# Four engines' step loops of a graph network kernel written out straight

## The chip, the cores and the metric

The kernel runs on one core of one Trainium2 chip. The metric is device time in microseconds (us) of one execution. A core has five engines with programs of their own: TensorE (PE, with weight loads listed as PEld), VectorE (DVE), ScalarE (ACT), GpSimd (POOL) and SyncE (SP). They meet through semaphores, and 16 DMA engines move data between memory (HBM) and the on-chip buffers.

## What is computed

The reference takes 100000 node rows of 128 floats and 50000 edges sorted by destination. It is a two-layer graph attention network, added to its input, followed by one attention block over the same edges with a feed-forward part and a gate over all nodes:

```python
h = jnp.maximum(_layernorm(x, axis=-1), 0.0)
x = x + _L0_gnn_ref(h, edge_index, ...)      # two GATv2 layers with self loops, relu after each
h = jnp.maximum(_layernorm(x, axis=-1), 0.0)
x = x + _L1_gnn_ref(h, edge_index, ...)
...
# in _L1_gnn_ref
xi = jax.nn.relu(Q[dst] + K[src] + s_concat @ WS.T)
logits = xi @ w_a
...
z = jnp.zeros_like(x).at[dst].add(alpha[:, None] * v_mix) * (1.0 + gate)
y = x + z
ffn = jax.nn.gelu(_layernorm(y, ...) @ ffn_w1.T + ffn_b1, approximate=False) @ ffn_w2.T + ffn_b2
y2 = y + ffn
s = sigmoid(relu(mean(y2, axis=0) @ se_w1.T + se_b1) @ se_w2.T + se_b2)
return y2 * s
```

## The kernel before

The program is six stages, one after the other, each with its own buffers and semaphores and a wait of all engines behind it. A **step** is the unit of work of a stage: 512 node rows (196 steps, NG) or 4 groups of 128 edges (98 steps, NB).

- **rows** (L2235 to L2381, 196 steps): loads 512 rows of x, normalises them (VectorE L2306, L85 to L95, L2315), runs the two layers on nodes alone (TensorE L2333 to L2354, ScalarE L2364 to L2379) and stores three tables. SyncE issues all of it: X in (L2259), tab_xx out (L2265), tab_h and tab_x out (L2272).
- **first and second attention layer** (98 steps each): GpSimd gathers rows of both ends of the edges (L225), TensorE projects, ScalarE and VectorE do the softmax, and the sums over sorted destinations run as scans. GpSimd also writes rows (L849) in the second.
- **edge** (L1247 to L1600, 98 steps): GpSimd gathers both rows of each edge. ScalarE carries, in this order in a step, the roots (L1362, L1364), the centring of the gathered rows (L1370, eight instructions), the scaling (L1377, eight), the affine rows (L1334, L1335), the exponentials (L1346), xi (L1340), the gate (L1352 to L1356) and the weighing (L1387, four).
- **feed-forward** (196 steps): VectorE normalises, TensorE multiplies up and down (L1745, L1751), ScalarE applies gelu, GpSimd takes inverse roots and adds up the total.
- **output** (196 steps): SyncE loads two tables (L1817, L1818), VectorE forms the result in two instructions (L1867, L1869), ScalarE issues the store.

What orders the work on each engine is `run_steps` (L41). It is given a list of parts with a lag each. In turn n it emits the part for step n - lag, for each part in the list. VectorE's calls carry `loop=False`: its program is written out for every step. The other engines' calls are in three pieces. The first `head` turns are straight, then a hardware loop runs `unroll` turns in its body, then the last turns are straight again:

```python
    deepest = max(lag for lag, _ in stages)
    head = -(-deepest // unroll) * unroll + unroll
    turns = max(0, (count - 1 - head) // unroll)
    ...
    if turns == 0 or not loop:
        for n in range(count + deepest):
            straight(n)
        return
    ...
    with eng.Fori(0, turns) as i:      # L60
```

`unroll` is 8 in the rows stage on SyncE and TensorE, DEEP (8) in the attention layers and the edge stage where it is given, and SLOTS (4) elsewhere. In the loop body a semaphore's wait value and a DMA's address depend on the turn, so they are held in registers. Register instructions are issued ahead of the work, and a compare and branch stands at the body's end.

Of the kernel before, what the change touches and what calls it, by code (L numbers as in the profile page):

```python
# [24 lines left out]
SLOTS = 4  # L25
# [202 lines left out]
def gat_first(nc, k, src_t, dst_t, rows_t, Wl, Wr, attc, brow):  # L228
# [7 lines left out]
    T, NB, N, E = k.T, k.NB, k.N, k.E  # L236
# [3 lines left out]
    DEEP = 2 * SLOTS  # L240
    out_t = rows_t[0:N, :]
    used = []
    with ExitStack() as ctx, ExitStack() as blocks:
# [87 lines left out]
        @block.sync  # L331
        def _(sp):
            def load_index(st):

                need(sp, gat[st.slot], 16 * gathers * st.k)
                stand_alone(sp, loads_passed)
                sp.dma_start(IB[:, st.slot], in_rows[:, steps(st), :]).then_inc(idx_in[st.slot], 16)

            def load_flags(st):
                need(sp, args_steps, (st.m - 7) * K_ARGS)  # L340
                stand_alone(sp, loads_passed)
                need(sp, counted, (st.m - 7) * B)
# [12 lines left out]

            def keep_x(st):
                sp.wait_ge(gat[st.slot], 16 * gathers * (st.k + 1))
                sp.dma_start(xe_rows[:, steps(st), :], XD[:, st.slot, :, P:2 * P]).then_inc(xe[st.slot], 16)

            def store_raw(st):  # L360
                sp.wait_ge(counted, (st.m + 1) * B)
                stand_alone(sp, loads_passed)
                sp.dma_start(raw_rows[:, steps(st), :], raw[:, st.slot]).then_inc(raw_out[st.slot], 16)

            def store_rows(st):
                sp.wait_ge(main_steps, (st.m + 1) * K_MAIN)
                stand_alone(sp, loads_passed)
                sp.dma_start(rows_to[:, steps(st), :], O[:, st.slot]).then_inc(dr_out[st.slot], 16)
                sp.dma_start(st_rows[:, steps(st), :], ST[:, st.wslot].rearrange("p t h c -> p t (h c)")).then_inc(st_out[st.wslot], 16)

            sp.wait_ge(zero_made, 1)
            run_steps(sp, NB, [(0, load_index), (1, load_flags), (1, load_row), (4, keep_x), (4, clear_z), (6, store_raw), (10, store_rows)], DEEP)
            for s in range(SLOTS):
                sp.wait_ge(raw_out[s], 16 * ((NB - 1 - s) // SLOTS + 1))
            sp.dma_start(found[:, :, :], raw_rows).then_inc(found_in, 16)
            sp.wait_ge(place_steps, K_PLACE)
            sp.dma_start(place_rows, place[:, :, :]).then_inc(place_out, 16)
            for s in range(SLOTS):
                sp.wait_ge(dr_out[s], 16 * ((NB - 1 - s) // SLOTS + 1))
            sp.wait_ge(ends_in, 32)  # L380
            sp.dma_start(rows_to[:, T - 1, :], ends[:, 0], allow_slow_non_contiguous=True).then_inc(ends_out, 16)
            sp.wait_ge(ends_out, 16)
            sp.wait_ge(place_out, 16)
            sp.wait_ge(clr, 16 * NB)
            for s in range(SLOTS):
                sp.wait_ge(xe[s], 16 * ((NB - 1 - s) // SLOTS + 1))

        @block.gpsimd
        def _(pool):
# [16 lines left out]

            run_steps(pool, NB, [(0, fetch)])
            for s in range(DEEP):
# [15 lines left out]
        def _(pe):  # L424
# [46 lines left out]

            run_steps(pe, NB, [(3, project), (3, look(0)), (2, turn), (3, look(1)), (4, logits), (3, look(2)), (5, values), (3, look(3))], DEEP)
            join_pe(pe)

        @block.scalar
        def _(act):
# [34 lines left out]

            run_steps(act, NB, [(3, fifth), (3, count(0)), (2, relu_rows), (3, count(1)), (3, count(2)), (5, exps), (3, count(3))], DEEP)
            join_act(act)
# [159 lines left out]
def gat_second(nc, k, src_t, out_t, res_t, Wl, Wr, attc, brow):  # L673
# [17 lines left out]
    with ExitStack() as ctx, ExitStack() as blocks:  # L691
# [93 lines left out]
        def _(sp):  # L785
# [31 lines left out]

            run_steps(sp, NB, [(0, load_index), (1, load_flags), (1, load_old), (6, load_x), (7, load_out), (10, store_rows)], DEEP)
            for s in range(SLOTS):
# [8 lines left out]
        def _(pool):  # L828
# [22 lines left out]

            run_steps(pool, NB, [(0, fetch), (7, write_rows)])
            pool.wait_ge(head_clear, 3)
# [18 lines left out]
        def _(pe):  # L872
# [49 lines left out]
            pe.wait_ge(att_ready, 1)  # L922
            run_steps(pe, NB, [(3, project), (2, turn), (4, logits), (5, values)], DEEP)
            join_pe(pe)

        @block.scalar
        def _(act):
# [30 lines left out]
            act.activation(straight_att[:, :], pU[:, 0:3 * H], ACT.Copy, scale=0.2).then_inc(att_ready, 1)  # L958
            run_steps(act, NB, [(5, exps), (3, bend), (2, relu_rows), (0, mask)], DEEP)
            join_act(act)  # L960
# [154 lines left out]
def edge_attention(nc, k):  # L1115
# [16 lines left out]
    with ExitStack() as ctx, ExitStack() as blocks:  # L1132
# [84 lines left out]
        @block.sync  # L1217
        def _(sp):
            def load_index(st):
                need(sp, gat[st.slot], 16 * B * st.k)  # L1220
                stand_alone(sp, loads_passed)
                sp.dma_start(IB[:, st.slot], in_rows[:, steps(st), 0]).then_inc(idx_in[st.slot], 16)

            def load_old(st):

                need(sp, tr_done, st.m - 7)
                stand_alone(sp, loads_passed)
                sp.dma_start(XX[:, st.wslot, B:R], rows_from[:, steps(st), :]).then_inc(old_in[st.wslot], 16)
# [21 lines left out]
            run_steps(sp, NB, [(0, load_index), (3, load_old), (3, load_inner), (10, load_offset), (13, load_out), (15, store_state)], DEEP)  # L1250

        @block.gpsimd
        def _(pool):
# [18 lines left out]

            run_steps(pool, NB, [(0, fetch), (13, write_rows)], DEEP)
            for s in range(DEEP):
# [8 lines left out]
        def _(pe):  # L1283
# [37 lines left out]

            run_steps(pe, NB, [(9, logits), (7, turn), (8, project), (9, values)], DEEP)
            join_pe(pe)

        @block.scalar
        def _(act):
# [280 lines left out]
def ffn_pass(nc, k):  # L1607
# [6 lines left out]
    with ExitStack() as ctx, ExitStack() as blocks:  # L1614
# [27 lines left out]
        def _(sp):  # L1642
# [10 lines left out]

            run_steps(sp, NG, [(0, load), (6, store)])
            for s in range(SLOTS):
# [3 lines left out]
        def _(pool):  # L1659
# [19 lines left out]
            pool.wait_ge(total_init, 1)  # L1679
            run_steps(pool, NG, [(1, rsqrt2), (0, rsqrt1), (6, add_rows)])  # L1680

# [50 lines left out]
        def _(pe):  # L1732
# [27 lines left out]

            run_steps(pe, NG, [(4, down), (2, turn), (3, up), (4, turn_back)])
            pe.wait_ge(sum_done, NG)
# [5 lines left out]
        def _(act):  # L1768
# [15 lines left out]

            run_steps(act, NG, [(4, down_bias), (2, affine), (3, gelu)])

# [4 lines left out]
def squeeze_and_out(nc, k):  # L1791
# [3 lines left out]
    with ExitStack() as ctx, ExitStack() as blocks:  # L1795
# [18 lines left out]
        def _(sp):  # L1814
# [4 lines left out]

            run_steps(sp, NG, [(0, load)])  # L1820

# [9 lines left out]
        def _(act):  # L1831
# [12 lines left out]

            run_steps(act, NG, [(0, store)])
            for s in range(SLOTS):
# [34 lines left out]
def build(nc, N, E, a):  # L1881
# [38 lines left out]
    with whole:  # L1920
# [310 lines left out]
        with ExitStack() as ctx, ExitStack() as blocks:  # L2231
# [23 lines left out]
            def _(sp):  # L2255
# [25 lines left out]
                run_steps(sp, NG, [(0, load), (3, store_xx), (6, store(h1N_ready, H1N, h1_t, h1_out)),  # L2281
                                   (8, store(x1_ready, X1, x1_t, x1_out))], 2 * SLOTS)
                sp.wait_ge(tables_out, 144)
# [5 lines left out]
            def _(pool):  # L2289
# [4 lines left out]

                run_steps(pool, NG, [(0, rsqrt)])

# [31 lines left out]
            def _(pe):  # L2328
# [27 lines left out]

                run_steps(pe, NG, [(0, turn_x), (3, turn_h2), (1, layer1), (2, layer2)], 2 * SLOTS)

            @block.scalar
            def _(act):  # L2360
# [19 lines left out]

                run_steps(act, NG, [(0, relu_x), (1, relu_h1), (2, relu_h2), (2, copy_h1)])  # L2381

# [47 lines left out]
```

## Time and profile before

| | us |
|---|---|
| three runs | 6230.59, 6237.34, 6241.92 |
| median | 6237.34 |
| profiled execution | 6232.09 |
| its span | 6230.3 |
| rows stage, 88 to 785 | 697 |
| first attention layer, 850 to 1935 | 1085 |
| second attention layer, 2004 to 3035 | 1031 |
| edge stage, 3166 to 4216 | 1050 |
| feed-forward stage, 4285 to 5831 | 1546 |
| output stage, 5844 to 6230 | 386 |

The stages' limits are read from the stretches in which each runs, since the whole span mixes them. The rest of the span, 435 us, is the setup and the work between stages. Over the span TensorE is busy 84%, VectorE 83%, ScalarE 55% and GpSimd 54%.
### The profile page before, as it was taken

How to read it: one execution, taken by the hardware profiler on the slowest of the kernel's cores; microseconds unless marked ns; L12 is line 12 of the kernel's file. 1: busy time of each engine (PE TensorE's matmuls, PEld its weight loads, DVE VectorE, ACT ScalarE, POOL GpSimd, SP SyncE). 2: the span in 40 equal slices, each digit the busy share in tenths (PEclk: the TensorE clock that was granted, in tenths of full speed). 3: DMA queues.
4: the chain of work that ended last, by engine and by line, in shares of the span. 5: the costliest groups of instructions: out<-in, count | busy, mean ns of one | idle time of the engine just before them, and what ended most of it. 6: DMA issues, size and time to landing. Idle time of an engine off the chain costs nothing. (4 is left out here: it accounts for less than half of the span.)

```text
span 6230.3 us, 112811 instructions
## 1 busy us (share of the span) xinstructions
PE 5227.2 (84%) x24185; PEld 3418.6 (55%) x24185; DVE 5162.5 (83%) x22411; ACT 3447.8 (55%) x8453; POOL 3345.0 (54%) x3183
## 2 busy tenths in 40 slices
PE   4999979999996999999578888886999999999400
PEld 2555556666664888888456665663444444444200
DVE  5999947777775888888688888877999999999676
ACT  3666656666663333333199999993555555555200
POOL 1222267777772777777567777763444444444100
PEclk8999989999997888888688888898999999999755
DMA  5999967766663444444233333322322323223699
GB/s 204 369 364 364 368 187 219 217 214 213 210 213 104 141 144 141 138 142 141 88 83 90 88 89 86 89 70 84 101 98 99 101 97 101 98 100 101 225 401 392
DMA packets 781599, 1055.02 MB, mean 169 GB/s; under 512 B 230869, under 2 KB 387196, under 8 KB 781260
## 3 DMA queue, kind: packets, MB, share of 16 engines
q1 hardware_dynamic: 670956, 835.86, 39.8%
q0 software_dynamic: 82080, 164.62, 9.5%
q10 hardware_dynamic: 28224, 51.39, 2.2%
q14 instruction: 293, 2.40, 0.1%
q8 instruction: 46, 0.75, 0.1%
HBM read 494.48 MB, written 573.46 MB: 171 GB/s over the span
## 5 line engine op out<-in xcount | busy, mean ns | idle before, releaser
L1745 PE MATMUL f_pH<-f_hT,F1T 128*128 128x512 f32 x1568 | 706.5, 593 | 0.0
L1751 PE MATMUL f_pF<-f_GT,F2T 128*128 128x512 f32 x1568 | 705.3, 592 | 0.0
L1666 POOL TENSOR_TENSOR f_r<-f_vu,half 128x4 f32<-128x4 f32 x196 | 199.3, 1017 | 758.1 <-DVE f_vu L95 758.1
L507 ACT ACTIVATE g_signs<-g_pF,g_FB 128x392 f32<-128x392 f32 x784 | 454.0, 586 | 254.5 <-PE g_pF L469 250.5
L1778 ACT ACTIVATE f_GT<-f_pH,fb 128x512 f32<-128x512 f32 x784 | 539.0, 687 | 100.8 <-PE f_pH L1745 97.7
L225 POOL DMA_INDIRECT e_XX<-tab_x,e_IB x392 | 432.5, 1103 | 160.8 <-issue 132.3
L2293 POOL TENSOR_TENSOR rstd<-vpe,half 128x4 f32<-128x4 f32 x196 | 204.6, 1044 | 564.5 <-DVE vpe L95 564.5
L1270 POOL DMA_INDIRECT tab_z<-e_O,e_OB x392 | 402.0, 1025 | 150.0 <-issue 147.9
L849 POOL DMA_INDIRECT tab_x<-g_O,g_OB x392 | 408.7, 1043 | 136.5 <-issue 132.0
L1783 ACT ACTIVATE f_fT<-f_pF,c_ffn_b 128x512 f32<-128x512 f32 x196 | 134.8, 688 | 627.5 <-PE f_pF L1751 627.5
L225 POOL DMA_INDIRECT g_XS<-tab_xx,g_IB x392 | 402.1, 1026 | 142.7 <-issue 122.1
L225 POOL DMA_INDIRECT g_XS<-tab_h,g_IB x392 | 412.8, 1053 | 121.9 <-issue 114.9
L225 POOL DMA_INDIRECT g_XD<-tab_xx,g_IB x392 | 409.2, 1044 | 124.1 <-issue 121.9
L1745 PEld LDWEIGHTS f_pH<-f_hT,F1T 128*128 128x128 f32 x1568 | 283.3, 191 | 282.4 <-issue 282.4
L1751 PEld LDWEIGHTS f_pF<-f_GT,F2T 128*128 128x128 f32 x1568 | 282.7, 190 | 281.7 <-issue 281.7
L469 PE MATMUL g_pF<-row_steps,g_begun 128*128 128x393 f32 x784 | 353.1, 533 | 87.7 <-ACT g_raw L509 87.7
L938 ACT ACTIVATE g_ST<-g_MH 128x16 f32<-128x16 f32 x98 | 22.8, 233 | 707.9 <-DVE g_A L1024 707.9
L1377 ACT ACTIVATE e_XX<-e_XX,e_nmr,e_Y 128x128 f32<-128x128 f32 x784 | 310.8, 479 | 0.1
L1701 DVE TENSOR_SCALAR f_X<-f_X,f_mean 128x128 f32<-128x128 f32 x784 | 288.5, 427 | 1.6 <-POOL f_r L1662 1.2
L1662 POOL TENSOR_TENSOR f_r<-f_vpe,half 128x4 f32<-128x4 f32 x196 | 204.9, 1046 | 157.9 <-DVE f_vpe L95 157.9
L1319 PE MATMUL e_pL<-c_w_a,e_xiT 128*128 128x1 f32 x784 | 121.6, 276 | 174.4 <-ACT e_xiT L1340 174.0
L1676 POOL TENSOR_TENSOR f_total<-f_total,f_O 128x512 f32<-128x512 f32 x195 | 247.9, 1272 | 10.6 <-DVE f_O L1724 10.5
(476 smaller groups left out, 16069.8 us busy)
## 6 DMA issues: line engine op xcount, KB each, us to landing
tab_xx<-X SPq DMA_DIRECT2D x196, 512.0 KB, 4.8
tab_st<-g_ST SPq DMA_DIRECT2D x196, 272.0 KB, 3.1
X<-in_x SPq DMA_DIRECT2D x196, 256.0 KB, 4.6
tab_h<-H1N SPq DMA_DIRECT2D x196, 256.0 KB, 4.6
tab_x<-X SPq DMA_DIRECT2D x196, 256.0 KB, 4.8
tab_z<-g_zero SPq DMA_DIRECT2D x98, 512.0 KB
f_X<-tab_x SPq DMA_DIRECT2D x196, 256.0 KB, 2.7
f_Z<-tab_z SPq DMA_DIRECT2D x196, 256.0 KB, 3.0
```

Of the source, the lines that this page charges most:

```text
L225: return pool.indirect_dma_start(to, None, table, bass.IndirectOffsetOnAxis(index, 0), bounds_check=last_row, oob_is_err=False)
L469: nc.tensor.matmul(pF[0:EP, 0:T + 1], begun[:, st.slot, t * EP:(t + 1) * EP], k.steps_of[:, :], start=True, stop=True).then_inc(looked, 1)
L507: act.activation(signs[:, i], pF[0:EP, 0:T], ACT.Sign, bias=FB[:, st.wslot, t, 2 + i:3 + i], scale=-1.0, accum_out=raw[:, st.slot, t, i:i ...
L849: pool.indirect_dma_start(out_t, bass.IndirectOffsetOnAxis(OB[:, st.slot, t:t + 1], 0), O[:, st.slot, t], None, bounds_check=last_row, oob ...
L1270: pool.indirect_dma_start(k.z_t[0:N, :], bass.IndirectOffsetOnAxis(OB[:, st.slot, t:t + 1], 0), O[:, st.slot, t], None, bounds_check=last_ ...
L1377: last = act.activation(XX[:, st.wslot, i], XX[:, st.wslot, i], ACT.Identity, bias=nmr[:, st.wslot, i:i + 1], scale=Y[:, st.wslot, R + i:R ...
L1662: pool.tensor_tensor(r1[:, st.slot], vpe[:, st.slot], k.half[:, 0:J], ALU.pow).then_inc(r1_in, 1)
L1676: pool.tensor_tensor(total[:, :, :], total[:, :, :], rows, ALU.add).then_inc(sum_done, 1)
L1701: c.put(v.tensor_scalar(X[:, s, j], X[:, s, j], mean[:, s, j:j + 1], 0.0, ALU.subtract, ALU.max))
L1745: nc.tensor.matmul(pH[c][:, :], k.F1T[:, c], hT[:, st.slot % 2], start=True, stop=True).then_inc(up_done, 1)
L1751: last = nc.tensor.matmul(pF[:, :], k.F2T[:, c], GT[:, st.slot % 2, c], start=c == 0, stop=c == 3)
L1778: act.activation(GT[:, st.slot % 2, c], pH[c][:, :], ACT.Gelu, bias=k.fb1[:, c:c + 1]).then_inc(gelu_ready, 1)
```

## The change

Every call of `run_steps` that did not have it gets `loop=False`: 22 in all, six each of ScalarE and SyncE, five each of GpSimd and TensorE. Nothing else is edited. Each engine executes the same work in the same order with the same waits. The register instructions and the branches are gone, wait values and addresses are constants, and the program text is longer.

```diff
@@ in the first attention layer
-            run_steps(sp, NB, [(0, load_index), (1, load_flags), (1, load_row), (4, keep_x), (4, clear_z), (6, store_raw), (10, store_rows)], DEEP)
+            run_steps(sp, NB, [(0, load_index), (1, load_flags), (1, load_row), (4, keep_x), (4, clear_z), (6, store_raw), (10, store_rows)], DEEP, loop=False)
...
@@ in the edge stage
-            run_steps(act, NB, [(4, roots), (2, centre_rows), (6, scale_rows), (7, affine_rows), (10, exps), (8, relu_xi), (8, gate), (10, weigh)], DEEP)
+            run_steps(act, NB, [(4, roots), (2, centre_rows), (6, scale_rows), (7, affine_rows), (10, exps), (8, relu_xi), (8, gate), (10, weigh)], DEEP, loop=False)
...
@@ in the output stage
-            run_steps(sp, NG, [(0, load)])
+            run_steps(sp, NG, [(0, load)], loop=False)
...
@@ in the rows stage
-                run_steps(pe, NG, [(0, turn_x), (3, turn_h2), (1, layer1), (2, layer2)], 2 * SLOTS)
+                run_steps(pe, NG, [(0, turn_x), (3, turn_h2), (1, layer1), (2, layer2)], 2 * SLOTS, loop=False)
```

The program text of TensorE has 2184 rows before and 7982 after, that of ScalarE 1369 and 4740, that of SyncE 1273 and 3887. A row is an instruction, or several equal ones in a line.

On ScalarE, at the end of the edge stage's loop before (e_GE is the gate, e_Wt the weighed rows, e_Y the roots, e_XX the gathered rows):

```order
1126 L1352 ACTIVATE e_GE<-e_pG 128x512
1127 L1353 ISA
1128 L1354 ACTIVATE e_GE<-e_GE,ones 128x512
1129 L1355 REGISTER_ALU
1130 L1356 ACTIVATE e_GE<-e_GE 128x512
1131 L1387 ACTIVATE e_Wt<-e_pV,e_Wt 128x128 x4
1132 L60 REGISTER_ALU
1133 L60 COMPARE_AND_BRANCH
1134 L1362 ACTIVATE e_Y<-e_V 128x16
```

and after, at one of the same places between two steps:

```order
3214 L1352 ACTIVATE e_GE<-e_pG 128x512
3215 L1354 ACTIVATE e_GE<-e_GE,ones 128x512
3216 L1356 ACTIVATE e_GE<-e_GE 128x512
3217 L1387 ACTIVATE e_Wt<-e_pV,e_Wt 128x128 x4
3218 L1362 ACTIVATE e_Y<-e_V 128x16
```

The work stands in the same order; the counter's update, the branch and the register instructions between are gone.

On SyncE, where the rows stage's loop begins before:

```order
94 L60 UNCONDITIONAL_BRANCH
95 L60 ISA
96 L77 ISA
97 L2259 ISA
98 L2259 DMA X<-in_x 128x4x128
99 L2262 REGISTER_ALU
100 L2265 ISA
101 L2265 DMA tab_xx<-X 128x1024
102 L2269 REGISTER_ALU
103 L2272 ISA
104 L2272 DMA tab_h<-H1N 128x512
```

and in the same place after:

```order
94 L2259 DMA X<-in_x 128x4x128
95 L2265 DMA tab_xx<-X 128x1024
96 L2272 DMA tab_h<-H1N 128x512
97 L2272 DMA tab_x<-X 128x512
98 L2259 DMA X<-in_x 128x4x128
```

A step is four DMA issues in both; after, nothing stands between them but their waits.

On TensorE, where the rows stage's loop begins before (pT, pM and pN are its accumulators):

```order
90 L2347 MATMUL pN<-ident,h1T 128x128 x4
91 L60 UNCONDITIONAL_BRANCH
92 L60 ISA
93 L77 REGISTER_ALU
94 L2333 MATMUL pT<-ident,X 128x128 x4
95 L2351 REGISTER_ALU
96 L77 REGISTER_ALU
97 L2354 MATMUL pN<-ident,h2T 128x128 x4
```

and after:

```order
90 L2347 MATMUL pN<-ident,h1T 128x128 x4
91 L2333 MATMUL pT<-ident,X 128x128 x4
92 L2354 MATMUL pN<-ident,h2T 128x128 x4
93 L2339 MATMUL pM<-h0T,W1l 128x512
94 L2344 MATMUL pM<-h1T,W2l 128x512
```

The five groups of matmuls of a step follow each other in the same order, now written out for all 196 steps instead of eight in a loop.

## Rows read from the trace of the kernel before

**Rows 1.** Stages: length, busy us (instructions) of PE, PEld, DVE, ACT, POOL; clock, DMA share, GB/s.

```profile
88.00:785.00 697.00, 662.06 (x3114) 387.04 (x3113) 640.01 (x3063) 468.62 (x779) 199.46 (x191) 1.00 1.00 362
...
850.00:1935.00 1085.00, 998.80 (x5184) 722.13 (x5183) 848.74 (x2891) 707.00 (x2482) 769.80 (x743) 0.95 0.67 207
...
2004.00:3035.00 1031.00, 1028.66 (x5988) 859.51 (x5987) 860.48 (x3075) 327.01 (x948) 791.50 (x755) 0.82 0.47 140
...
3166.00:4216.00 1050.00, 876.69 (x4762) 640.24 (x4762) 888.40 (x5350) 1025.55 (x2789) 773.21 (x724) 0.88 0.31 85
...
4285.00:5831.00 1546.00, 1540.66 (x4677) 730.63 (x4675) 1463.61 (x6738) 814.50 (x1169) 639.70 (x580) 1.00 0.29 98
...
5844.00:6230.00 386.00, 0.00 (x0) 0.00 (x0) 270.44 (x392) 0.00 (x0) 0.00 (x0) 0.50 1.04 397
```

**Rows 2.** Waits in the edge stage: engine, line, waited for, us, times, longest.

```profile
DVE e_eps L1453 <- ACT e_XX L1370: 104.6, 79, 2.8
...
ACT e_Y L1362 <- issue: 10.4, 8, 1.5
```

**Rows 3.** ScalarE's timeline at a loop wrap of the edge stage: start, length, idle before.

```profile
3493.38 0.21 ACT L1362 ACTIVATE e_Y<-e_V 128x16 f32<-128x16 f32 x1 [1.22 <-issue]
```

**Rows 4.** Edge stage: eight steps of straight head, and one turn of ScalarE's loop.

```profile
3200.00:3288.56 88.56, 73.56 (x402) 54.31 (x402) 77.96 (x474) 87.79 (x241) 67.66 (x65) 0.88 0.33 90
...
3400.50:3490.80 90.30, 75.26 (x408) 55.31 (x408) 77.94 (x474) 88.00 (x241) 68.28 (x64) 0.88 0.31 87
```

**Rows 5.** TensorE's branches of line L60 over the span: count, ns min/median/max.

```profile
L60 PEldq COMPARE_BRANCH  x97: 76/208/233, 161.7 to 5767.7; - x97
```

**Rows 6.** Stretches of straight head and of loop in the two attention layers.

```profile
870.00:958.00 88.00, 81.52 (x427) 58.65 (x426) 69.49 (x238) 57.99 (x205) 68.08 (x66) 0.96 0.71 219
...
1700.00:1788.00 88.00, 81.19 (x426) 59.55 (x425) 67.51 (x229) 58.09 (x203) 64.75 (x63) 0.94 0.70 217
2100.00:2185.30 85.30, 85.30 (x499) 71.31 (x498) 71.64 (x257) 27.53 (x81) 66.06 (x64) 0.82 0.49 143
...
2600.00:2685.30 85.30, 85.30 (x498) 71.40 (x497) 71.56 (x257) 27.60 (x80) 66.09 (x64) 0.82 0.47 142
```

**Rows 7.** DMA queues, rows stage: first 88 to 132, then 152 to 775; packets, MB, share.

```profile
q8 instruction: 2, 0.03, 0.4%
q14 instruction: 4, 0.03, 0.2%
...
q14 instruction: 26, 0.21, 0.1%
```

**Rows 8.** DMA queues, code pieces alone: 125.5 to 127, then 150 to 152.5.

```profile
q8 instruction: 1, 0.02, 6.1%
...
q8 instruction: 1, 0.02, 3.5%
q14 instruction: 1, 0.01, 0.8%
```

**Rows 9.** Rows stage: VectorE's timeline after the code pieces, its wait for X, SyncE's issue.

```profile
131.59 0.87 DVE L2306 BATCH_NORM_STATS2 bn<-X 128x6 f32<-128x128 f32 x4 [0.63 <-DMA X<-in_x]
...
154.24 0.87 DVE L2306 BATCH_NORM_STATS2 bn<-X 128x6 f32<-128x128 f32 x4 [1.48 <-DMA X<-in_x]
...
157.67 0.86 DVE L2306 BATCH_NORM_STATS2 bn<-X 128x6 f32<-128x128 f32 x4
...
DVE bn L2306 <- DMA X<-in_x: 20.4, 52, 1.5
...
L2259 SPq DMA_DIRECT2D X<-in_x x189: 545/854/1220, 90.3 to 765.7; - x189
```

**Rows 10.** Output stage: SyncE's rows of L1817, and what VectorE waits for.

```profile
L1817 SPq DMA_DIRECT2D o_X<-tab_x x192: 328/333/351, 5845.0 to 6218.7; - x192
L1817 SPq FUSED_REGOPS  x188: 55/55/55, 5844.9 to 6211.0; - x188
...
DVE o_O L1867 <- DMA o_Y<-tab_y: 106.0, 187, 1.2
```

More of the change, by code:

```diff
@@ L405, in fetch @@
                     gather(pool, XD[:, s, t], dst_t, IB[:, s, t, 1:2], last_row).then_inc(gat[s], 16)
-            run_steps(pool, NB, [(0, fetch)])
+            run_steps(pool, NB, [(0, fetch)], loop=False)
             for s in range(DEEP):
@@ L470, in look @@
                 return one
-            run_steps(pe, NB, [(3, project), (3, look(0)), (2, turn), (3, look(1)), (4, logits), (3, look(2)), (5, values), (3, look(3))], DEEP)
+            run_steps(pe, NB, [(3, project), (3, look(0)), (2, turn), (3, look(1)), (4, logits), (3, look(2)), (5, values), (3, look(3))], DEEP, loop=False)
             join_pe(pe)
@@ L510, in count @@
                 return one
-            run_steps(act, NB, [(3, fifth), (3, count(0)), (2, relu_rows), (3, count(1)), (3, count(2)), (5, exps), (3, count(3))], DEEP)
+            run_steps(act, NB, [(3, fifth), (3, count(0)), (2, relu_rows), (3, count(1)), (3, count(2)), (5, exps), (3, count(3))], DEEP, loop=False)
             join_act(act)
@@ L816, in store_rows @@
                 sp.dma_start(st_rows[:, steps(st), :], ST[:, st.wslot].rearrange("p t h c -> p t (h c)")).then_inc(st_out[st.wslot], 16)
[L818 removed]
+            run_steps(sp, NB, [(0, load_index), (1, load_flags), (1, load_old), (6, load_x), (7, load_out), (10, store_rows)], DEEP, loop=False)
             for s in range(SLOTS):
@@ L850, in write_rows @@
                                             bounds_check=last_row, oob_is_err=False).then_inc(rows_out[st.slot], 16)
-            run_steps(pool, NB, [(0, fetch), (7, write_rows)])
+            run_steps(pool, NB, [(0, fetch), (7, write_rows)], loop=False)
             pool.wait_ge(head_clear, 3)
@@ L922, in _ @@
             pe.wait_ge(att_ready, 1)
-            run_steps(pe, NB, [(3, project), (2, turn), (4, logits), (5, values)], DEEP)
+            run_steps(pe, NB, [(3, project), (2, turn), (4, logits), (5, values)], DEEP, loop=False)
             join_pe(pe)
@@ L958, in _ @@
             act.activation(straight_att[:, :], pU[:, 0:3 * H], ACT.Copy, scale=0.2).then_inc(att_ready, 1)
-            run_steps(act, NB, [(5, exps), (3, bend), (2, relu_rows), (0, mask)], DEEP)
+            run_steps(act, NB, [(5, exps), (3, bend), (2, relu_rows), (0, mask)], DEEP, loop=False)
             join_act(act)
@@ L1248, in store_state @@
                 sp.dma_start(st_rows[:, steps(st), :], ST[:, st.wslot]).then_inc(st_out[st.wslot], 16)
-            run_steps(sp, NB, [(0, load_index), (3, load_old), (3, load_inner), (10, load_offset), (13, load_out), (15, store_state)], DEEP)
+            run_steps(sp, NB, [(0, load_index), (3, load_old), (3, load_inner), (10, load_offset), (13, load_out), (15, store_state)], DEEP, loop=False)
         @block.gpsimd
@@ L1271, in write_rows @@
                                             bounds_check=last_row, oob_is_err=False).then_inc(rows_out[st.slot], 16)
-            run_steps(pool, NB, [(0, fetch), (13, write_rows)], DEEP)
+            run_steps(pool, NB, [(0, fetch), (13, write_rows)], DEEP, loop=False)
             for s in range(DEEP):
@@ L1320, in logits @@
                 last.then_inc(lg_done, 1)
-            run_steps(pe, NB, [(9, logits), (7, turn), (8, project), (9, values)], DEEP)
+            run_steps(pe, NB, [(9, logits), (7, turn), (8, project), (9, values)], DEEP, loop=False)
             join_pe(pe)
@@ L1652, in store @@
                 sp.dma_start(k.rows_of(k.y2_t, st), O[:, st.slot]).then_inc(y2_out[st.slot], 16)
-            run_steps(sp, NG, [(0, load), (6, store)])
+            run_steps(sp, NG, [(0, load), (6, store)], loop=False)
             for s in range(SLOTS):
@@ L1679, in _ @@
             pool.wait_ge(total_init, 1)
-            run_steps(pool, NG, [(1, rsqrt2), (0, rsqrt1), (6, add_rows)])
+            run_steps(pool, NG, [(1, rsqrt2), (0, rsqrt1), (6, add_rows)], loop=False)
         @block.vector
@@ L1759, in turn_back @@
                 last.then_inc(back_done, 1)
-            run_steps(pe, NG, [(4, down), (2, turn), (3, up), (4, turn_back)])
+            run_steps(pe, NG, [(4, down), (2, turn), (3, up), (4, turn_back)], loop=False)
             pe.wait_ge(sum_done, NG)
@@ L1783, in down_bias @@
                 act.activation(fT[:, st.slot % 2], pF[:, :], ACT.Identity, bias=k.col["ffn_b2"][:, :]).then_inc(fT_ready, 1)
-            run_steps(act, NG, [(4, down_bias), (2, affine), (3, gelu)])
+            run_steps(act, NG, [(4, down_bias), (2, affine), (3, gelu)], loop=False)
         blocks.close()
@@ L1843, in store @@
                 act.dma_start(k.rows_of(k.a["out"], st), O[:, st.slot]).then_inc(rows_out[st.slot], 16)
-            run_steps(act, NG, [(0, store)])
+            run_steps(act, NG, [(0, store)], loop=False)
             for s in range(SLOTS):
@@ L2281, in _ @@
                 run_steps(sp, NG, [(0, load), (3, store_xx), (6, store(h1N_ready, H1N, h1_t, h1_out)),
-                                   (8, store(x1_ready, X1, x1_t, x1_out))], 2 * SLOTS)
+                                   (8, store(x1_ready, X1, x1_t, x1_out))], 2 * SLOTS, loop=False)
                 sp.wait_ge(tables_out, 144)
@@ L2293, in rsqrt @@
                     pool.tensor_tensor(rstd[:, st.slot], vpe[:, st.slot], half[:, 0:J], ALU.pow).then_inc(rstd_ready, 1)
-                run_steps(pool, NG, [(0, rsqrt)])
+                run_steps(pool, NG, [(0, rsqrt)], loop=False)
             @block.vector
@@ L2379, in relu_h2 @@
                     act.activation(h2T[:, st.slot % 2], pM2[:, :], ACT.Relu, bias=col["b2"][:, :]).then_inc(h2T_ready, 1)
-                run_steps(act, NG, [(0, relu_x), (1, relu_h1), (2, relu_h2), (2, copy_h1)])
+                run_steps(act, NG, [(0, relu_x), (1, relu_h1), (2, relu_h2), (2, copy_h1)], loop=False)
             blocks.close()
```

## The prediction

> **What bounds the kernel now.** I read the table of the stages first [rows 1], then what waits in each. The profiled execution took 6232.09 us, of which 6230.3 are its span; the median of the three runs shown is 6237.34, so a change worked out on the profile is carried over to that median as a difference. 0.2% of it is 12.5 us, about what a measurement of this kernel can tell from no change; "faster" below means under 6224.9, "slower" over 6249.8.
>
> The program is six stages with a wait of all engines between them, and each has another limit. The rows stage (88 to 785) keeps the DMA engines at a share of 1.00 and moves 362 GB/s, with VectorE at 640 of 697 us close behind. In the second attention layer (2004 to 3035) TensorE is busy for 1028.7 of 1031 us. In the edge stage (3166 to 4216) it is ScalarE, 1025.6 of 1050. In the feed-forward stage TensorE has 1540.7 of 1546 and VectorE 1463.6. The output stage is DMA alone, 1.04 at 397 GB/s. The first attention layer (850 to 1935) has no single full engine; TensorE is nearest, 998.8 of 1085. So taking loops away can pay only where the looping engine is the one that is full, and it can cost where the DMA engines are.
>
> **Edge stage: the gain.** VectorE waits here for ScalarE's centring (L1370) for 104.6 us, and ScalarE itself waits for almost nothing: 10.4 us in eight gaps ahead of L1362, put down to "issue" [rows 2]. Those gaps are the loop. ScalarE's loop is eight steps long, L1387 is the last work of a turn and L1362 the first of the next, and the timeline of one wrap shows 1.22 us of idle between them [rows 3]. The windows show that this is on the path. A straight piece of eight steps takes 88.56 us with 241 instructions; a turn measured from branch to branch has the same 241 and takes 90.30 [rows 4]. The difference, 1.74 us, is more than the gap alone, and may hold some of the noise of a window's ends. Eight wraps are taken. By the idle time the gain is 10.4 us, by this window 8 x 1.74 = 13.9. I take **-11.5 us** between them, nearer to the idle time, which counts all eight. Nothing else becomes late next within the 1.2 us: VectorE has 888 of 1050 us and TensorE 877. I read the gap as the engine waiting for the code of the loop's start. [...]
>
> **The other ScalarE, GpSimd and TensorE loops outside the rows stage: nothing.** The head of each program is already straight today, so the trace holds both forms side by side. In the second layer, 85.30 us of straight head have 499 matmuls on TensorE and 85.30 us of loop 498 [rows 6]; in the first layer 88 us have 427 and 426 [rows 6]. The wraps are covered by work queued in TensorE, and the straight form brings nothing and costs nothing. For the feed-forward stage I have no such pair and go by these two. One matmul in 500 is 0.2%, over the 1085 + 1031 + 1546 us of the three stages 7 us either way; these are the bounds, and I take 0. If that cover is gone, TensorE's branches of 208 ns [rows 5], 97 in the whole program, are worth at most 20 us.
>
> **Rows stage: the loss.** Straight code is not free where the DMA engines are full, because the code itself comes by DMA. In 44 us of straight head TensorE fetched two pieces of code (q8, 16 KB each) and the other engines four (q14, 8 KB); in the 623 us of loop that follow TensorE fetched none and the others 26 [rows 7]. A further TensorE piece came at 151 us [rows 8], so straight TensorE code asks for one about every 25 us, or 623 / 25 = 25 more over what is now loop. The other engines go from 26 to at most 4 x 623 / 44 = 57, so 31 more; VectorE's, straight already, are in both.
>
 Every load and store of this stage is spread over all engines and its semaphore waits for the last, so one late engine makes the load late. That is what VectorE shows: after the fetch at 126 it waits 0.63 us for X, after the pair at 151 it waits 1.48 us, where all its 52 waits for X together are 20.4 us, 0.39 each [rows 9]. After the second one the next step starts 3.43 us later, against a mean step of 697 / 196 = 3.56, so a little is regained, 0.13 us a step, and part of each wait may come back before the next fetch seven steps on.
>
> Bounds for a TensorE piece are 0 (all regained) and 1.40 us (all kept), and I take the wait after the lone fetch, 0.63. For an 8 KB piece they are 0 and 0.32; I take 0.14, the same share of its time. The sum is 25 x 0.63 + 31 x 0.14 = 15.8 + 4.3 = **+20 us**, with ends at 0 and 25 x 1.40 + 31 x 0.32 = 45. [...]
>
> What the loop takes off in this stage is SyncE's register work ahead of each load, and SyncE's issue of X takes 854 ns there and 333 in the output stage [rows 9, 10]: it is held back by full queues, and what it saves starts a DMA earlier into a queue that is full. I take 0.
>
> **Output stage.** SyncE drops 188 register operations of 55 ns [rows 10], 10.3 us if each lay on the path. VectorE waits 106.0 us for loads that the DMA engines cannot bring sooner at a share of 1.04 [rows 1, 10], so I take 0 of it. Against it stand some more code pieces, of which this stage has little: 4 x 0.32 = 1.3. **+1 us**.
>
> **Sum:** -11.5 + 20 + 1 = +9.5 us; 6232.1 becomes 6241.6 in a profile, and 6237.3 becomes **6247** as a median. Within 0.2%, on the slow side.
>
> **Rivals.**
> 1. Code fetches cost nothing on the path: rows 0, out 0, edge -11.5, so 6226, just inside the bound. For it: the 0.13 us a step that VectorE regains would give back 0.9 us in seven steps. Against: the DMA share of 1.00, and two waits out of two after a TensorE fetch.
> 2. Fetches paid in full (slower): each delay adds to the next since no DMA engine has spare time in the rows stage, +45 there, so 6237 - 11.5 + 45 + 1 = 6272. It decides from 0.72 us per TensorE piece (the 8 KB ones in proportion): 25 x 0.72 + 31 x 0.16 + 1 - 11.5 = 12.5. For it: 1.48 us of wait after the pair. Against: it asks for nothing to be regained.
> 3. Gains beyond the edge stage: fetches hidden and SyncE's register work in the output stage on the path after all, -11.5 - 10.3, so 6216. For it: SyncE is waited for through the loads there. Against: the DMA share.
> 4. The change does not take the stall away: straight ScalarE code in the edge stage stops at its own code boundaries as often as the loop at its wraps. Then +21, so 6258. Against: its straight head runs through 241 instructions in 88.56 us without such a gap [rows 4].
>
> **How the numbers follow.** My forecast, with a price of 0.35 to 0.72 us per TensorE piece, gives 6238 to 6250, all within the bound: 0.36. Rival 1 and what lies between it and the forecast has 0.18, half of it faster than 6224.9 by the spread of the small terms (-7 in the layers). Rival 2, every price above 0.72, has 0.30, rival 3 0.11, rival 4 0.05. Faster: 0.11 + 0.09 = 0.20. Slower: 0.30 + 0.05 = 0.35. Same: 0.36 + 0.09 = 0.45. Range: 6219 to 6270, from between rivals 3 and 1 up to nearly the full price of rival 2; the layers' +7 lies inside it.
>
> **What would show it.** ScalarE's idle time ahead of L1362 in the edge stage gone, and the stage 11 us shorter: the gain. Some 29 TensorE code pieces in the rows stage instead of 4, the mean step at about 3.67 us instead of 3.56, VectorE's wait for X near 40 us instead of 20: the loss and its mechanism. If the fetches are there and the wait for X is not longer, rival 1; if that wait grows by over 40 us, rival 2. TensorE's instructions per stretch in the two attention layers and the feed-forward stage as before. The prediction is wrong in kind if a stage that is neither rows nor edge moves by over 8 us, for example if the first layer's steps fall into another rhythm.

## The result

The changed kernel takes 6223.65 us (median of 20 runs, 6216.76 to 6235.13), the kernel before 6231.89 (20 runs). The ratio is 0.9986, with a 95% interval of 0.998 to 0.9992: 8.2 us, or 0.14%, faster. That is inside the 0.2% that the prediction called the same, but it is clear of the noise and on the other side: 9.5 us slower was forecast. The forecast of 6247 started from 6237.34, the median of three runs; over 20 runs the kernel before is at 6231.89, so 5.4 of the 23 us between forecast and measurement lie in the start and not in the change. One run of the kernel before took 9505.65 us, a slow one, and does not count in the ratio. The profiled execution took 6226.38 us, its span is 6224.6.

The stages of the changed kernel, each from its first to its last work (length, then busy us and instructions of PE, PEld, DVE, ACT and POOL, the clock, the DMA share and GB/s):

```profile
88.30:787.80 699.50, 662.07 (x3112) 386.61 (x3111) 638.02 (x3060) 464.79 (x777) 199.75 (x191) 1.00 1.00 362
...
855.60:1940.90 1085.30, 999.70 (x5176) 723.09 (x5175) 848.30 (x2890) 706.51 (x2479) 771.87 (x742) 0.95 0.67 208
...
2008.20:3040.70 1032.50, 1030.18 (x5994) 860.03 (x5993) 860.15 (x3076) 327.16 (x949) 793.80 (x756) 0.82 0.47 141
...
3171.60:4209.80 1038.20, 872.41 (x4762) 639.50 (x4762) 888.38 (x5354) 1024.55 (x2791) 762.97 (x724) 0.89 0.31 87
...
4279.90:5825.80 1545.90, 1542.47 (x4676) 730.59 (x4674) 1462.58 (x6733) 808.82 (x1170) 640.29 (x580) 1.00 0.29 98
...
5838.40:6224.60 386.20, 0.00 (x0) 0.00 (x0) 270.32 (x391) 0.00 (x0) 0.00 (x0) 0.50 1.04 396
```

Against [rows 1], five of the six stages are where they were put. The edge stage went from 1050 to 1038. The two attention layers (1085, 1032), the feed-forward stage (1546) and the output stage (386) stand within 2 us. The rows stage is the one that was mis-sized: 699.5 us, against 697 before, where 717 was forecast.

In the edge stage the gap of [rows 3] is gone. The timeline of ScalarE at the same place between two steps has no idle time ahead of L1362, which now starts before the last L1387 has ended:

```profile
3406.61 1.13 ACT L1387 ACTIVATE e_Wt<-e_pV,e_Wt 128x128 f32<-128x128 f32 x4
3407.61 0.23 ACT L1362 ACTIVATE e_Y<-e_V 128x16 f32<-128x16 f32 x1
```

In the rows stage TensorE's code pieces came nearly as predicted (29), the other engines' fewer (19 more, where 31 were forecast). The DMA queues from 88 to 785 us (packets, MB, share of 16 engines) have 27 TensorE pieces where there were 4, and 51 of the other engines where there were 32; first the kernel before, then the changed one:

```profile
q14 instruction: 32, 0.26, 0.1%
q8 instruction: 4, 0.07, 0.0%
...
q8 instruction: 27, 0.44, 0.2%
q14 instruction: 51, 0.42, 0.2%
```

But VectorE's wait for X in that stage (us, times, longest) hardly grew, from 20.4 [rows 9] to 26.3, where 40 were expected:

```profile
DVE bn L2306 <- DMA X<-in_x: 26.3, 50, 2.3
```

And SyncE's issue of X (count, ns min/median/max) takes longer, 1024 ns at the median against 854 [rows 9]:

```profile
L2259 SPq DMA_DIRECT2D X<-in_x x189: 546/1024/1599, 89.9 to 766.4; - x189
```

So either the pieces cost nothing on the path (rival 1), or they did cost and something else in the same stage paid for them. SyncE is the suspect for the second, since its program changed there too. The experiments separate the two.

### The profile page after: what moved, and what is told of

The parts are those of the page before. It is cut to its first block and busy times, and to the rows that moved or that the text cites. A ratio compares the mean times of both kernels' runs of the same rounds, so it can differ in the third digit from the quotient of the medians.

```text
span 6224.6 us, 98973 instructions
## 1 busy us (share of the span) xinstructions
PE 5230.9 (84%) x24185; PEld 3420.1 (55%) x24185; DVE 5159.8 (83%) x22411; ACT 3437.9 (55%) x8453; POOL 3340.7 (54%) x3183
## 5 line engine op out<-in xcount | busy, mean ns | idle before, releaser
L1676 POOL TENSOR_TENSOR f_total<-f_total,f_O 128x512 f32<-128x512 f32 x195 | 248.2, 1273 | 10.6 <-DVE f_O L1724 10.5
```

What stands on the lines that cost most here:

```text
L1676: pool.tensor_tensor(total[:, :, :], total[:, :, :], rows, ALU.add).then_inc(sum_done, 1)
```

## Experiments

Each kernel below is the kernel before with some of the 22 calls changed, or the changed kernel with one put back. Differences are of medians against the kernel before, timed in the same session; the stage is the window from ScalarE's first to its last L2379.

| kernel | rows stage, us | wait for X, us | kernel against before, us | ratio, 95% interval |
|---|---|---|---|---|
| before | 696.3 | 20.4 | | |
| TensorE straight in rows | 714.6 | 40.3 | +14.6 | 1.0024 (1.0014 to 1.0034) |
| SyncE straight in rows | 689.6 | 12.1 | -5.3 | 0.9991 (0.9982 to 1.0) |
| TensorE and SyncE straight in rows | 702.4 | 29.4 | +2.1 | 1.0003 (0.9994 to 1.0012) |
| all four straight in rows | 698.0 | 24.7 | -2.8 | 0.9991 (0.9983 to 1.0) |
| changed, but TensorE looped in rows | 692.1 | 16.0 | -18.2 | 0.9972 (0.9962 to 0.9981) |
| changed, but rows all looped | 697.0 | 20.0 | -10.6 | 0.9982 (0.9973 to 0.999) |
| changed | 699.5 | 26.3 | -8.2 | 0.9986 (0.998 to 0.9992) |

Five executions in which the rows stage is wholly looped have it at 696.3 to 698.7 us, so a difference of 4 us in a stage is seen and one of 2 is not. The differences below are taken against 696.3, the shortest of the five; against the longest a gain is 2.4 us larger and a loss 2.4 us smaller.

### Parts of the change alone

**TensorE alone in the rows stage.**

```diff
-                run_steps(pe, NG, [(0, turn_x), (3, turn_h2), (1, layer1), (2, layer2)], 2 * SLOTS)
+                run_steps(pe, NG, [(0, turn_x), (3, turn_h2), (1, layer1), (2, layer2)], 2 * SLOTS, loop=False)
```

> The kernel before with one line changed: TensorE written straight in the rows stage alone. TensorE code pieces in the rows stage go from 4 to about 27, everything else stays looped. Theory A (a piece delays one DMA engine, VectorE waits once, and the steps that follow run at their floor and win it back): rows stage 697 to 701 us, kernel within 4 us of before, the steps right after a piece at about 3.30 us. Theory B (the pieces do cost their 0.63 us each, and something else in the rows stage, SyncE's shorter program, paid for it in the changed kernel): rows stage 710 to 716 us, kernel +14 us.

It was theory B. The stage's window, then the code pieces, then the wait, in three views:

```profile
87.60:802.20 714.60, 665.92 (x3113) 390.72 (x3112) 638.60 (x3063) 465.72 (x778) 199.33 (x191) 0.99 0.98 354
```

```profile
q8 instruction: 27, 0.44, 0.3%
q14 instruction: 32, 0.26, 0.1%
```

```profile
DVE bn L2306 <- DMA X<-in_x: 40.3, 51, 2.7
```

The same number of waits (51, before 52) is twice as long. VectorE's busy time is as before (638.6, before 640.0), and the bytes moved per second fell from 362 to 354. 23 more pieces cost 18.3 us of stage, 0.80 us each (0.69 against the longest looped stage), and the wait for X grew by about as much, 19.9. By the start times of the pieces and of L2306 in the trace, some 32 of those 40 us of wait lie within 6 us after a TensorE piece, a window that covers under a quarter of the stage.

The landings in the trace show how the wait comes about. Each of the 196 loads of X lands in 16 counts on its semaphore, as each of the 588 stores does (16 DMA engines, 16 counts), and L2306 starts 0.02 us after the last of them at every wait for X. 12 of the stage's waits are over 1 us. All 12 end within 6 us after a TensorE piece has started, and in each the sixteenth count came 0.80 to 2.39 us behind the fifteenth, against 0.21 us at the median of the stage's loads. Their first fifteen counts lay within 0.80 to 1.63 us, against 0.98 at the median. So in the long waits one count of sixteen stands apart. Each piece is a single packet, of 0.92 to 2.06 us.

**All four engines straight in the rows stage.**

```diff
-                                   (8, store(x1_ready, X1, x1_t, x1_out))], 2 * SLOTS)
+                                   (8, store(x1_ready, X1, x1_t, x1_out))], 2 * SLOTS, loop=False)
...
-                run_steps(pool, NG, [(0, rsqrt)])
+                run_steps(pool, NG, [(0, rsqrt)], loop=False)
...
-                run_steps(pe, NG, [(0, turn_x), (3, turn_h2), (1, layer1), (2, layer2)], 2 * SLOTS)
+                run_steps(pe, NG, [(0, turn_x), (3, turn_h2), (1, layer1), (2, layer2)], 2 * SLOTS, loop=False)
...
-                run_steps(act, NG, [(0, relu_x), (1, relu_h1), (2, relu_h2), (2, copy_h1)])
+                run_steps(act, NG, [(0, relu_x), (1, relu_h1), (2, relu_h2), (2, copy_h1)], loop=False)
```

> The kernel before with the four looping engines straight in the rows stage alone. Theory A (pieces won back): rows stage 697 to 701 us, kernel +0 to +4 us. Theory B (pieces paid for by SyncE): the same 699.5 as in the changed kernel, while the run with TensorE alone is 10 us or more longer. Both agree here; the two runs together tell.

698.0 us of stage with the same 27 pieces: the other three engines' straight programs give back 16.6 of TensorE's 18.3 us. Rival 1 falls here, since the pieces are not free.

**ScalarE alone in the edge stage.**

```diff
-            run_steps(act, NB, [(4, roots), (2, centre_rows), (6, scale_rows), (7, affine_rows), (10, exps), (8, relu_xi), (8, gate), (10, weigh)], DEEP)
+            run_steps(act, NB, [(4, roots), (2, centre_rows), (6, scale_rows), (7, affine_rows), (10, exps), (8, relu_xi), (8, gate), (10, weigh)], DEEP, loop=False)
```

> The kernel before with one line changed: ScalarE straight in the edge stage alone. If the whole gain is the eight wraps of ScalarE: edge stage 1050 to 1038 us, kernel -11 to -12 us, the same as or a little more than the changed kernel's -8. If the gain needs the other engines straight too (GpSimd, SyncE): less than -6 us.

The edge stage takes 1037.5 us and the kernel is 11.9 us shorter. The whole gain of that stage is this one line; the other engines' loops there cost nothing.

**The changed kernel with the rows stage looped.**

```diff
-                run_steps(pe, NG, [(0, turn_x), (3, turn_h2), (1, layer1), (2, layer2)], 2 * SLOTS, loop=False)
+                run_steps(pe, NG, [(0, turn_x), (3, turn_h2), (1, layer1), (2, layer2)], 2 * SLOTS)
...
```

> The changed kernel with the rows stage's four programs put back into loops. Theory A: rows stage back to 697, kernel 0 to 4 us shorter than the changed one, so -8 to -12 against before. Theory B says the same here unless SyncE's shorter program gained more than the pieces cost, in which case it is longer than the changed kernel.

697.0 us of rows stage, -10.6 against before. This is the edge stage's gain again, and the other stages' straight programs add nothing to it.

### Which engine pays

**SyncE alone in the rows stage**, and **TensorE and SyncE**: the first line pair of the diff of all four, and the first with the third line pair.

> The kernel before with SyncE alone written straight in the rows stage. TensorE alone straight cost 14.6 us, all four together cost nothing, so one of the other three pays 15 to 18 us back. Theory C (SyncE's register work, some 330 ns a step, sat on the path of the loads and is gone whatever TensorE does): rows stage 697 to about 680 us, kernel -15 us. Theory D (SyncE ahead only keeps more loads queued, which hides a code piece but gives nothing where there is none): rows stage 693 to 698, kernel within 4 us.

> The kernel before with TensorE and SyncE straight in the rows stage. If SyncE is the one that pays, by C or by D: rows stage 696 to 701 us, kernel 0 to -3 us, as with all four. If ScalarE or GpSimd pays: rows stage 710 to 716, kernel +12 to +15 as with TensorE alone.

SyncE alone, first the stage's window, then VectorE's and SyncE's own waits:

```profile
88.70:778.30 689.60, 662.17 (x3112) 386.63 (x3111) 640.76 (x3057) 469.03 (x777) 199.49 (x191) 1.00 1.01 366
```

```profile
DVE bn L2306 <- DMA X<-in_x: 12.1, 37, 1.1
...
SPq L2259 <- DVE X L2322: 29.4, 30, 1.3
```

With TensorE:

```profile
87.60:790.00 702.40, 663.19 (x3112) 388.39 (x3111) 638.21 (x3063) 465.41 (x778) 199.34 (x191) 1.00 1.00 360
```

```profile
DVE bn L2306 <- DMA X<-in_x: 29.4, 46, 2.6
```

Neither C (-17 us of stage) nor D (none) fits, and TensorE with SyncE, at 702.4, lies just above the 696 to 701 that was expected if SyncE pays. SyncE is worth 6.7 us of stage where TensorE is looped and 12.2 where TensorE is straight (714.6 to 702.4). The kernel's ratio with SyncE alone reaches up to 1.0, so the first of these rests on the stage, which is 689.6 us here and 691.4 in the best version below, whose rows stage is the same. So it saves something in any case, and it hides part of the pieces besides: a piece costs 0.80 us beside a looped SyncE and 12.8 / 23 = 0.56 beside a straight one. Beside the straight programs of all the others it is 7.4 / 23 = 0.32 (699.5 less 692.1, the last row of the table less the third from below). What changed for SyncE stands in its own wait: before its loads the buffer (VectorE's L2322) now holds it for 29.4 us in the whole stage, where in the kernel before it was 3.5:

```profile
SPq L2259 <- DVE X L2322: 3.5, 4, 1.2
```

It comes so far ahead that it waits for room. ScalarE's and GpSimd's straight programs moved the stage by -4.4 us with TensorE straight (702.4 to 698.0) and by +2.5 with it looped (689.6 to 692.1). These have opposite signs and are near the spread, so they are left open.

**Where SyncE's time goes.** SyncE's timelines (start, length, operation) show a step of four DMA issues. Before, in the loop:

```profile
300.13 0.83 SPq L2272 DMA_DIRECT2D tab_x<-X  x1
301.22 0.91 SPq L2259 DMA_DIRECT2D X<-in_x  x1
302.31 0.80 SPq L2265 DMA_DIRECT2D tab_xx<-X  x1
303.30 0.34 SPq L2272 DMA_DIRECT2D tab_h<-H1N  x1
303.74 1.04 SPq L2272 DMA_DIRECT2D tab_x<-X  x1
```

and in the changed kernel:

```profile
300.25 0.83 SPq L2272 DMA_DIRECT2D tab_x<-X  x1
301.18 1.02 SPq L2259 DMA_DIRECT2D X<-in_x  x1
302.29 1.04 SPq L2265 DMA_DIRECT2D tab_xx<-X  x1
303.38 0.45 SPq L2272 DMA_DIRECT2D tab_h<-H1N  x1
303.87 1.04 SPq L2272 DMA_DIRECT2D tab_x<-X  x1
```

Between the end of one issue and the start of the next lie 0.26, 0.18, 0.19 and 0.10 us before, and 0.10, 0.09, 0.05 and 0.04 after: 0.45 us less in this step. Over the steps from 160 to 760 us the medians of these four gaps add up to 0.74 us before and 0.23 after. The issues themselves grew longer (for X 854 to 1024 ns at the median). When X is issued, 1.5 MB or more of SyncE's transfers are under way 173 times of 196, where before it was 94 times. In the kernel before, after the first four, an issue of X took 0.54 to 0.56 us with 0.75 to 1.0 MB under way and 0.83 to 0.89 with 1.25 to 1.5 MB. That fuller queues hold the issues back is the reading, which no run isolates: at 1.5 MB itself an issue also takes longer in the changed kernel, 1.03 us against 0.89. Of 0.45 x 176 looped steps = 79 us of SyncE's time, 7 to 12 reach the stage.

**The same time put back.** Four waits that are always met, ahead of each DMA issue of SyncE's straight program, in the changed kernel with TensorE's rows stage looped (the third pair of the diff of all four, undone):

```diff
+                def pad(sp, st):
+                    if st.m >= 8:
+                        for _ in range(4):
+                            sp.wait_ge(xn_ready, 1)
...
+                    pad(sp, st)
                     sp.dma_start(X[:, st.wslot, :, P:2 * P], rows_of(a["x"], st)).then_inc(x_in[st.wslot], 16)
```

> The changed kernel with TensorE's rows stage alone put back into its loop. Theory C: rows stage 680 to 684 us, kernel 15 us shorter than the changed one, -23 to -27 against before. Theory D: rows stage 694 to 698, 0 to 4 us shorter than the changed one.

> The changed kernel with TensorE's rows stage looped, and SyncE's straight rows program given four waits that are already met ahead of each DMA issue, about the 0.45 us a step that its register instructions took in the loop. If SyncE's time between issues is what its straight form saves: rows stage back from 692 to 696 to 699 us, VectorE's wait for X back from 16 to 20 us or more, kernel -10 to -13 us against before. If it is the constant addresses and waits themselves: rows stage 692 and kernel -18, as without the waits.

Without the waits (line numbers as before):

```profile
88.00:780.10 692.10, 661.55 (x3112) 386.67 (x3111) 639.82 (x3061) 467.25 (x778) 199.44 (x191) 1.00 1.01 365
```

```profile
DVE bn L2306 <- DMA X<-in_x: 16.0, 42, 1.2
```

and with them (here VectorE's L2306 is L2314):

```profile
88.80:785.40 696.60, 662.77 (x3112) 386.69 (x3111) 642.87 (x3057) 470.98 (x777) 199.43 (x191) 1.00 1.00 362
```

```profile
DVE bn L2314 <- DMA X<-in_x: 17.5, 43, 1.2
```

Without the waits the stage, 692.1, again lies between theory C (680 to 684) and theory D (694 to 698). With them it goes back to 696.6, that of a looped SyncE, though addresses and wait values are constants, and the medians of the four gaps add up to 0.74 us again. The wait for X grew by 1.5 us only, not to 20. The kernel is at -13.8 us, where -10 to -13 was expected, and its ratio (0.9975, 0.9965 to 0.9984) overlaps that without the waits. The waits also lengthen SyncE's program: the stage has 63 code pieces of 8 KB where it had 51, and these 12 may have cost part of the 4.5 us by which the stage moved. So the run supports that the time between issues is what is saved, and does not settle it: the spread is some 2 us, and the pieces are a rival left open.

**Half of TensorE's steps straight**, as a test of the price per piece:

```diff
-    head = -(-deepest // unroll) * unroll + unroll
+    head = -(-deepest // unroll) * unroll + unroll + more      # more=88 for TensorE in the rows stage
```

> The kernel before with TensorE's straight head in the rows stage made 88 turns longer, so that about half of its steps are straight and half looped, in one execution. If the price is per code piece (TensorE straight throughout: 27 pieces instead of 4, rows stage 714.6 instead of 696.3, 0.80 us a piece): about 15 pieces, all in the first half, rows stage 705 us, kernel +7 us, and the mean step of the straight half about 0.10 us longer than that of the looped half. If straight TensorE code costs through something else than its pieces, the halves or the sum will not split so.

16 pieces, a stage of 706.2 us, kernel +5.3 us (0.9997 to 1.0015). The stage's sum is as expected: 9.9 us for 12 pieces, 0.83 each (0.63 against the longest looped stage). The split does not come out. The windows hold 86 steps of the straight part, then 86 of the looped part:

```profile
149.10:463.40 314.30, 294.63 (x1376) 171.97 (x1376) 287.08 (x1378) 207.22 (x345) 89.85 (x87) 0.99 1.00 359
463.40:774.60 311.20, 293.47 (x1378) 171.04 (x1376) 287.56 (x1377) 207.97 (x345) 89.75 (x87) 1.00 1.00 362
```

That is 0.036 us a step between the halves, not 0.10. The same steps of the kernel before take 308.8 and 309.2 us, so the straight part is 5.5 us longer and the looped part 2.0, the latter without a piece of TensorE's. The straight part holds 12 pieces where the same steps before held 1, which is 0.50 us each, and 2.4 of the 9.9 us lie outside both windows. Why is not known; 2 us is about what two executions differ by. So the sign of the price is shown, and its size only as some 0.5 to 0.8 us beside a looped SyncE.

### What a loop's wrap costs ScalarE

> The kernel before with ScalarE's loop of the edge stage given a body of 16 steps instead of 8: 3 branches taken instead of 8. If the price is per wrap, 1.4 us: gaps ahead of L1362 three, 4 us in all, edge stage 1050 to about 1043 us, kernel -7 us. If it grows with the body (twice the code to come back): three gaps of 2.5 us or more, edge stage 1046 to 1050.

> The kernel before with ScalarE's loop of the feed-forward stage given a body of 32 steps instead of 4 (its wraps take some 0.1 us to the next instruction now). If the length of the body makes the stall of the edge stage: about five wraps, each with 2 us or more from the branch to ScalarE's next instruction. If it is something of the edge stage's own: 0.1 us as before. Time about as before either way, within 10 us.

Both give a loop a longer body, 16 steps instead of 8 for ScalarE in the edge stage and 32 instead of 4 in the feed-forward stage:

```diff
-    turns = max(0, (count - 1 - head) // unroll)
+    span = unroll * body
+    turns = max(0, (count - 1 - head) // span)
...
-        for u in range(unroll):
+        for u in range(span):
```

In the edge stage the waits list of ScalarE (L1363 is L1362 before) has three gaps where there were eight, each as long as before (1.2 us), not longer:

```profile
ACT e_Y L1363 <- issue: 3.5, 3, 1.2
```

The stage takes 1041.9 us, 8.4 less than before, where 7 were expected; the kernel -4.2 us (0.9985 to 1.0004), which the time alone could not tell. In the feed-forward stage the branch and the register instruction behind it (start in us) show the wrap itself. First the edge stage's loop and the feed-forward stage's short loop in the kernel before, then the long one:

```profile
L60 ACTq COMPARE_BRANCH  x1: 45/45/45, 3490.7 to 3490.7; - x1
L60 ACTq FUSED_REGOPS  x1: 59/59/59, 3493.2 to 3493.2; - x1
...
L60 ACTq COMPARE_BRANCH  x1: 45/45/45, 5326.3 to 5326.3; - x1
L60 ACTq FUSED_REGOPS  x1: 44/44/44, 5326.4 to 5326.4; - x1
```

```profile
L61 ACTq COMPARE_BRANCH  x1: 45/45/45, 5327.5 to 5327.5; - x1
L61 ACTq FUSED_REGOPS  x1: 44/44/44, 5329.9 to 5329.9; - x1
```

2.5 us, 0.1 us and 2.4 us. The stall of the edge stage appears in another stage when its body is made long, so it comes with the length of the body, and it does not grow when the edge stage's body is doubled. What ScalarE waits for stands in the DMA queues between the branch and the next register instruction: one code piece of 8 KB, here for the wrap of the edge stage and for the long one of the feed-forward stage (3490.7 to 3493.2 and 5327.5 to 5329.9 us):

```profile
q14 instruction: 1, 0.01, 1.0%
...
q14 instruction: 1, 0.01, 0.8%
```

In each of the 15 long wraps of the three kernels (eight, three and four) exactly one such piece starts, 0.86 to 1.22 us after the branch; in the 45 short wraps of the feed-forward stage before, none does. The prediction had only read the gap as a wait for code; this shows it, though some 1.1 us between the end of the piece and the next instruction stay unexplained. In the feed-forward stage nobody pays: ScalarE waits there 621.1 us for TensorE in any case, and the one execution took 6233.44 us, 2.8 above the median of the kernel before. From the branch to the next register instruction each of the 15 long wraps takes 2.4 to 2.8 us.

### The best version

> The kernel before with ScalarE straight in the edge stage and SyncE straight in the rows stage, nothing else. Theory C: -11.5 - 15 = -27 us against before, the shortest of all. Theory D: -11 to -12, as with the edge stage alone.

Two lines changed, ScalarE's in the edge stage and SyncE's in the rows stage (both diffs stand above), give -15.8 us (0.9967 to 0.9985). All 22 but TensorE's in the rows stage give -18.2 (0.9962 to 0.9981). The first lies between the two theories (-27, and -11 to -12), as SyncE's straight program alone did. The two kernels are not apart. The second is faster than the changed kernel by its median (-18.2 against -8.2): the same change, less the one line that costs.

## Why the prediction missed

1. **Edge stage, -11.5.** Measured -11.8 in the stage, -11.9 in the kernel for the line alone. Rival 4, that straight code would stall as often, is out.
2. **Layers and feed-forward stage, 0.** Within 2 us each.
3. **Output stage, +1.** 386.2 us against 386, with 10 code pieces instead of 5. SyncE's register work there (188 operations of 55 ns [rows 10]) was hidden, as the DMA share of 1.04 said.
4. **Code pieces in the rows stage, +20.** For TensorE the mechanism and nearly its size were right: 27 pieces (29 expected), 18 us of stage when nothing else is changed (15.8 expected), the wait for X at 40.3 us (near 40 expected). The price of 0.63 us a piece was taken from one wait; the run gives 0.69 to 0.80. Of the two waits that the step leaned on, the 1.48 us after the pieces at 151 us is one late count of a load (1.47 us behind the fifteenth). The 0.63 us after the piece at 126 us is not: that load's last count came 0.07 us after the fifteenth. The 8 KB pieces, put at 4.3 us, came 19 more where 31 were expected and left no cost that these runs can tell from none.
5. **SyncE in the rows stage, 0.** This is the step that failed: "it is held back by full queues, and what it saves starts a DMA earlier into a queue that is full. I take 0." SyncE straight is worth 6.7 us alone and 12.2 beside straight TensorE code. The row that the step rested on was right, the long issue of X (that full queues hold it is a reading), but it is a median (545 to 1220 ns), and VectorE's 20.4 us of waits for X are the times when a load came late all the same. An earlier issue pays there: with SyncE straight that wait is 12.1 us alone, and 29.4 instead of 40.3 beside straight TensorE code. Within 6 us after a TensorE piece it falls from some 32 to 22 us. That SyncE's straight program gives this back is shown by the pairs of runs; that it does so through the time between its issues is supported and not settled.

The forecast kept the loss and left out the gain in the same stage. The changed kernel's difference of -8.2 us lies near the -11.5 of rival 1 for another reason: the pieces are not free, they are paid for, 12.2 of 18.3 us by SyncE. That the time still came out inside the 0.2% called the same is luck: it rests on a loss and a gain in one stage that nearly cancel, and the prediction had only the loss.

## What to carry to other kernels

In this kernel a loop cost either at its wrap (0.1 us for short bodies, 2.4 us for long ones) or through the register work between instructions. Look for the first on an engine that hardly waits, here ScalarE in the edge stage, and for the second on one that issues transfers, here SyncE. Straight code is itself DMA traffic, here 27 pieces of 16 KB instead of 4 for TensorE: in the rows stage, where the DMA engines are full, it paid to leave TensorE looped, which has the most code (-18.2 us instead of -8.2), and to write SyncE straight, which issues (689.6 us of stage instead of 696.3). And a part is not free because its engine is "held back": look whether someone waits for what it issues, and price the gain there, not only the loss.

## What was not expected of the hardware

One TensorE code piece of 16 KB, 0.045 us of bandwidth at 362 GB/s, cost up to 0.80 us of a stage whose DMA engines are full. The two TensorE pieces of [rows 8] are one packet each, of 1.46 and 1.39 us, and VectorE waits for the last of the 16 counts of a load. In the kernel before that last count came over 1 us behind the fifteenth in one load of X out of 196, the one under way at the piece of 151 us: 1.47 us, where the median is 0.11, and VectorE waited 1.48 us for it. No count of the loads around the piece of 126 us was late by more than 0.16 us. With TensorE straight 25 loads have a last count over 1 us late, and 17 of them ended within 8 us after the start of a TensorE piece. One packet and one late count of sixteen are the prediction's one late engine, as far as a trace shows it, which names no packet's engine. The price fell to 0.56 us when SyncE was written straight. And a wrap of 2.4 us and one of 0.1 us stand on the same engine in the same stage of two kernels that differ in the length of that loop's body alone; the long one fetches code, the short one does not.
